# Token rows that carry their own number, slot and weights in a two-expert layer

**Trace summary.** How to read it: one execution, slowest core, us unless ns; L and a number is a source line. 1 busy time by engine, 2 the same in 40 slices (tenths; PEclk the granted TensorE clock), 3 DMA queues, 4 the chain that set the end, 5 groups by cost and what they waited for, 6 DMA issues and landing times.

```text
span 3284.5 us, 82893 instructions; the slowest of 8 cores (3219.5 to 3284.5 us)
## 1 busy us (share of the span) xinstructions
PE 3044.4 (93%) x33903; PEld 1875.9 (57%) x34274; DVE 637.1 (19%) x1105; ACT 2207.3 (67%) x2481; POOL 546.7 (17%) x581
## 2 busy tenths in 40 slices
PE   5689988899999999999999998889999999999998
PEld 3455544454555555555555554446777777766766
DVE  6721111111111111111111103343111111111111
ACT  6789988899999999999999999881111111111111
POOL 1000341000000000000000010113333333323322
PEclk9799999999999999999999999999999999888889
DMA  9956547977756655655655640114727764666210
GB/s 278 289 174 201 176 83 104 145 125 141 141 120 150 137 123 142 154 127 143 143 114 140 149 142 34 65 55 133 174 59 179 180 139 95 169 173 166 58 19 1
DMA packets 151385, 438.42 MB, mean 133 GB/s; under 512 B 85360, under 2 KB 85568, under 8 KB 112496
## 3 DMA queue, kind: packets, MB, share of 16 engines
q0 software_dynamic: 76256, 266.88, 36.8%
q1 hardware_dynamic: 74768, 166.21, 18.6%
HBM read 651.08 MB, written 174.67 MB: 251 GB/s over the span
## 4 chain that ended last, share of the span: by engine, by line
PE 63%; ACT 24%; issue 7%; DVE 3%; DMA 2%; SPq 0%; DVEq 0%; another core or an unknown queue 0%; POOLq 0%; POOL 0%; ACTq 0%
ACT pt L935 24%; PE psA L856 21%; PE psB L731 12%; PE psA L713 11%; PE psB L877 5%; PE psV L643 3%; PE psK L635 3%; PE psV L877 3%; PE psK L877 2%; DMA xst<-x 2%; PE psK L639 1%; PE psV L789 1%; PE psK L789 1%; ACT xnTs L905 0%; DVE cx L1235 0%
## 5 line engine op out<-in xcount | busy, mean ns | idle before, releaser
L935 ACT ACTIVATE pt<-psA 128x1024 bf16<-128x1024 f32 x2048 | 1911.9, 1048 | 99.6 <-PE psA L713 81.1
L731 PEld LDWEIGHTS psB<-vx,pt 128*128 128x128 bf16 x16384 | 617.8, 98 | 519.8 <-issue 519.5
L731 PE MATMUL psB<-vx,pt 128*128 128x65 bf16 x16384 | 867.7, 196 | 43.3 <-issue 22.3
L713 PE MATMUL psA<-qt,kt 64*128 64x512 bf16 x4096 | 807.8, 389 | 76.3 <-ACT pt L935 30.0
L856 PE MATMUL psA<-xtb,ring 128*128 128x256 bf16 x5888 | 692.4, 284 | 3.3 <-DVE hidb L1336 3.3
L856 PEld LDWEIGHTS psA<-xtb,ring 128*128 128x128 bf16 x5888 | 598.5, 102 | 98.6 <-issue 6.2
L972 ACT ACTIVATE silb<-psA 128x512 f32<-128x512 f32 x184 | 109.8, 597 | 558.4 <-PE psA L856 558.4
L713 PEld LDWEIGHTS psA<-qt,kt 64*128 64x128 bf16 x4096 | 202.2, 93 | 434.2 <-issue 346.6
L562 POOL DMA_INDIRECT ring<-wsc,widx x276 | 276.0, 1000 | 637.3 <-PE psA L856 361.8
L643 PE MATMUL psV<-wqkv,xnTs 128*128 128x128 bf16 x4096 | 369.4, 221 | 3.8 <-issue 3.5
L635 PE MATMUL psK<-xnTs,wqkv 128*128 128x512 bf16 x785 | 286.7, 401 | 19.6 <-DVE kt L998 9.3
(11 more groups left out here) (178 smaller groups left out, 1161.5 us busy)
## 6 DMA issues: line engine op xcount, KB each, us to landing
xnTs<-xnT SPq DMA_DIRECT2D x91, 1024.0 KB, 7.5
wsc<-gate_up POOLq DMA_DIRECT2D x64, 1024.0 KB, 9.5
xst<-x SPq DMA_DIRECT2D x64, 512.0 KB, 14.2
wsc<-down POOLq DMA_DIRECT2D x32, 1024.0 KB, 10.1
xnT<-xnTs SPq DMA_DIRECT2D x16, 1024.0 KB, 10.6
xs<-zero POOLq DMA_DIRECT2D x1, 11776.0 KB, 49.2
xre<-x SPq DMA_DIRECT2D x16, 512.0 KB, 3.4
out<-outst POOLq DMA_DIRECT2D x16, 512.0 KB, 3.3
```

Source lines behind the costliest of these rows:

```text
L713: mm = E.matmul(psA[:, o:o + 512], kt[p % 2][hh * 64:hh * 64 + 64, kc * 128:(kc + 1) * 128], qt_[p % 2][hh * 64:hh * 64 + 64, qb * 512:(qb ...
L731: mm = E.matmul(psB[:, hh * 512 + j * 65:hh * 512 + j * 65 + 65], pt[:, po:po + 128], vx[p % 2][:, vo:vo + 65], start=(kc == 0 and j == 0) ...
L935: E.activation(pt[:, (g % 4) * 1024:(g % 4 + 1) * 1024], psA[:, (g % 2) * 1024:(g % 2 + 1) * 1024], AF.Exp, bias=EXP_BIAS, scale=0.125).th ...
```

**Starting point.**

| what | value |
|---|---|
| timed runs, median (lowest to highest) | 3460.11 us (3429.76 to 3602.61) |
| profiled execution | 3286.12 us, span 3284.5 us on core 4 |
| spans of the 8 cores | 3219.5 to 3284.5 us |
| median span and mean clock, cores 0-3 / cores 4-7 | 3232.7 us, 0.978 / 3249.7 us, 0.960 |
| TensorE busy / ScalarE busy / GpSimd busy | 93% / 67% / 17% of the span |
| exponentials on ScalarE (L935) | 2048, 1048 ns each: 1911.9 us busy, 99.6 us idle before them |
| clearing `xs` | 1 transfer, 11776 KB, 49.2 us to landing |
| scatters of token rows into `xs` | 32 of 128 rows, landing in 2.8 to 2.9 us, 329 to 453 us on core 4 |
| scatters into `slot` on core 3 | 32, issued from 453.13 to 492.18 us |
| scatters into `slot` on core 4 | 32, issued from 463.14 to 503.33 us |
| transposing loads of `xs` | 23, landing in 5.3 us (median) |

**Task.**

```python
xn = layernorm(x)                                  # x: (2, 8192, 1024)
attn = layernorm(xn + attention(xn, 16 heads of 64)) * gamma + beta
p = softmax(xn @ gate_w)                           # 8 experts
w, e = top_k(p, 2); w = w / sum(w)
ffn = sum over the 2 chosen e: w * ((silu(xn @ gate[e]) * (xn @ up[e])) @ down[e])
out = x + attn + ffn                               # experts 1024 -> 2048 -> 1024
```

**Patch.** A row of `xs` becomes 1056 two-byte elements in place of 1024: the 1024 of the token, then four float32 numbers (token number plus 1, first slot plus 1, and the two weights), then padding. The row scatters thus carry the numbers along, and the table `slot`, its filling, its 32 scatters and its reading are gone. After the rows have arrived, one strided transfer reads the four numbers of every slot, and `slot_table` on VectorE works out token and weight of each slot: the slot compares its own number with the first slot carried, and takes the first or the second weight; an empty slot holds token 0 and is sent past the end. The clearing becomes 23 transfers, one every 8 steps from step 64. The row scatters become one tile (two scatters) every 64 steps, from step 280 to step 1240, between the weight transfers. The transposing loads read the first 1024 elements of each longer row.

```diff
+XR = D + 32
+CLEAR_AT, CLEAR_EVERY = 64, 8
+SPREAD_AT, SPREAD_EVERY = 280, 64
+INFO_AT = SPREAD_AT + SPREAD_EVERY * 16 + 16
...
-    d_xno = nc.dram_tensor("xno", [Q, D], BF16, kind="Internal").ap()
-    d_xs = nc.dram_tensor("xs", [NBK * BT, D], BF16, kind="Internal").ap()
-    d_slot = nc.dram_tensor("slot", [NBK * BT, 2], F32, kind="Internal").ap()
+    d_xno = nc.dram_tensor("xno", [Q, D], U16, kind="Internal").ap()
+    d_xs = nc.dram_tensor("xs", [NBK * BT, XR], U16, kind="Internal").ap()
...
-                    out=xtb[:, (b % 3) * DC * BT:(b % 3 + 1) * DC * BT].rearrange("p (c n) -> p c n", c=DC),
-                    in_=d_xs[b * BT:(b + 1) * BT, :]).then_inc(d_xb[b % 3], 16)
+                    out=xtb[:, (b % 3) * DC * BT:(b % 3 + 1) * DC * BT].bitcast(U16).rearrange("p (c n) -> p c n", c=DC),
+                    in_=d_xs[b * BT:(b + 1) * BT, 0:D]).then_inc(d_xb[b % 3], 16)
...
-                        in_=ctxb[:].rearrange("p (t d) -> p t d", t=TQ)).then_inc(d_xn, 16)
+                        in_=ctxb[:].bitcast(U16).rearrange("p (t d) -> p t d", t=TQ)).then_inc(d_xn, 16)
             next_weights(0)
-            E.wait_ge(v_cst, 2)
-            E.wait_ge(t_s, KC)
-            E.dma_start(out=d_xs.rearrange("(p n) d -> p n d", p=128),
-                        in_=zero[:].unsqueeze(1).to_broadcast([128, NBK * BT // 128, D])).then_inc(d_z, 16)
-            E.wait_ge(v_ro, N_RO)
-            E.wait_ge(d_xn, 16)
-            E.wait_ge(d_z, 16)
-            for t in range(TQ):
-                xo = xown[:, (t % 2) * D:(t % 2 + 1) * D]
-                E.wait_ge(t_s, 2 * KC + 4 * t)
+            for i in range(2):
+                E.memset(xown[:, i * XR + D:(i + 1) * XR], 0).then_inc(g_ex, 1)
+
+            def clear_slots(i):
+
+                if i == 0:
+                    E.wait_ge(v_cst, 2)
+                E.wait_ge(t_s, CLEAR_AT + CLEAR_EVERY * i + 1)
+                E.dma_start(out=d_xs.rearrange("(p n) d -> p n d", p=128)[:, 2 * i:2 * i + 2, :],
+                            in_=zero[:].unsqueeze(1).to_broadcast([128, 2, XR])).then_inc(d_z, 16)
+
+            def load_own(t):
                 if t >= 2:
                     E.wait_ge(d_sx[t % 2], 32 * (t // 2))
-                E.dma_start(out=xo, in_=d_xno[t * 128:(t + 1) * 128, :]).then_inc(d_xo[t % 2], 16)
+                E.wait_ge(d_xn, 16)
+                E.dma_start(out=xown[:, (t % 2) * XR:(t % 2) * XR + D],
+                            in_=d_xno[t * 128:(t + 1) * 128, :]).then_inc(d_xo[t % 2], 16)
+
+            def spread_own(t):
+
+                o = (t % 2) * XR
+                E.wait_ge(t_s, SPREAD_AT + SPREAD_EVERY * t + 1)
+                if t == 0:
+                    E.wait_ge(v_ro, N_RO)
+                    E.wait_ge(d_z, 16 * NBK)
+                    E.wait_ge(v_tk, 1)
+                    E.wait_ge(g_ex, 2)
+                E.tensor_copy(xown[:, o + D:o + D + 8].bitcast(F32), info[:, t, :]).then_inc(g_in, 1)
+                E.wait_ge(g_in, t + 1)
                 E.wait_ge(d_xo[t % 2], 16 * (t // 2 + 1))
                 for idx in (idxa, idxb):
                     E.indirect_dma_start(
                         out=d_xs, out_offset=bass.IndirectOffsetOnAxis(ap=idx[:, t:t + 1], axis=0),
-                        in_=xo, in_offset=None).then_inc(d_sx[t % 2], 16)
-
-
-            E.wait_ge(v_tk, 3)
-            E.dma_start(out=d_slot.rearrange("(p n) o -> p (n o)", p=128), in_=slots[:]).then_inc(d_si, 16)
-            E.wait_ge(d_si, 16)
-            for t in range(TQ):
-                E.wait_ge(t_s, 3 * KC + 4 * t)
-                for k, idx in enumerate((idxa, idxb)):
-                    E.indirect_dma_start(
-                        out=d_slot, out_offset=bass.IndirectOffsetOnAxis(ap=idx[:, t:t + 1], axis=0),
-                        in_=chosen[:, k, t, :], in_offset=None).then_inc(d_sw, 16)
-            E.wait_ge(d_sw, 16 * 2 * TQ)
-            E.dma_start(out=slots3, in_=d_slot.rearrange("(b p) o -> p b o", p=128)).then_inc(d_sl, 16)
-
+                        in_=xown[:, o:o + XR], in_offset=None).then_inc(d_sx[t % 2], 16)
+
+            def load_info():
+
+                for i in range(2):
+                    E.wait_ge(d_sx[i], 16 * TQ)
+                E.dma_start(out=slot_in[:].bitcast(U16).rearrange("p (b o) -> p b o", o=8),
+                            in_=d_xs.rearrange("(b p) o -> p b o", p=128)[:, :, D:D + 8]).then_inc(d_sl, 16)
+
+            load_own(0)
+            load_own(1)
 
             k = 0
-            for p in range(NP - 1):
-                if p and p + 2 < NP:
-                    next_weights(p)
-                while k < NPC and CAST_AT + CAST_EVERY * k < STEPS * (p + 1):
-                    E.wait_ge(t_s, CAST_AT + CAST_EVERY * k + 1)
+            for g in range(NSTEP - STEPS):
+                if g % STEPS == 0 and g and g // STEPS + 2 < NP:
+                    next_weights(g // STEPS)
+                if g >= CLEAR_AT and (g - CLEAR_AT) % CLEAR_EVERY == 0 and (g - CLEAR_AT) // CLEAR_EVERY < NBK:
+                    clear_slots((g - CLEAR_AT) // CLEAR_EVERY)
+                if g >= SPREAD_AT and (g - SPREAD_AT) % SPREAD_EVERY == 0 and (g - SPREAD_AT) // SPREAD_EVERY < TQ:
+                    t = (g - SPREAD_AT) // SPREAD_EVERY
+                    if 1 <= t < TQ - 1:
+                        load_own(t + 1)
+                    spread_own(t)
+                if g == INFO_AT:
+                    load_info()
+                if k < NPC and g == CAST_AT + CAST_EVERY * k:
+                    E.wait_ge(t_s, g + 1)
                     e, sub = k // NPIECE, k % NPIECE
...
+                E.tensor_copy(info[:, :, 1], pmax[:])
                 E.tensor_sub(psm[:], psm[:], pmax[:])
                 E.tensor_tensor(out=by_token(prod), in0=by_token(posm), in1=per_token(pmax),
                                 op=ALU.is_equal).then_inc(v_ro, 1)
                 E.tensor_mul(prod[:], prod[:], routw[:]).then_inc(v_ro, 1)
                 n += 1
                 E.wait_ge(v_ro, n)
-                E.tensor_reduce(chosen[:, 0, :, 1], by_token(prod), AX.X, ALU.add).then_inc(v_ro, 1)
-                n += 1
-                E.wait_ge(v_ro, n)
-                E.tensor_sub(prod[:], routw[:], prod[:]).then_inc(v_ro, 1)
-                n += 1
-                E.wait_ge(v_ro, n)
-                E.tensor_reduce(chosen[:, 1, :, 1], by_token(prod), AX.X, ALU.add).then_inc(v_ro, 1)
-                assert n + 1 == N_RO
+                E.tensor_reduce(info[:, :, 2], by_token(prod), AX.X, ALU.add)
+                E.tensor_sub(rest[:], routw[:], prod[:]).then_inc(v_ro, 1)
+                n += 1
+                E.wait_ge(v_ro, n)
+                E.tensor_reduce(info[:, :, 3], by_token(rest), AX.X, ALU.add).then_inc(v_ro, 1)
+                assert n + 1 == N_RO, n
...
+            def slot_table():
+
+                same_slot = slot_if[:, 0:2 * NBK]
+                part = slot_if[:, 2 * NBK:4 * NBK]
+                empty = slot_if[:, 4 * NBK:6 * NBK]
+                E.wait_ge(d_sl, 16)
+                E.tensor_tensor(out=same_slot, in0=slot_in3[:, :, 1], in1=slotn[:], op=ALU.is_equal)
+                E.tensor_scalar(out=empty, in0=slot_in3[:, :, 0], scalar1=0.0, scalar2=PAST_ROW + 1.0,
+                                op0=ALU.is_equal, op1=ALU.mult).then_inc(v_si, 1)
+                E.wait_ge(v_si, 1)
+                E.tensor_tensor(out=part, in0=same_slot, in1=slot_in3[:, :, 3], op=ALU.mult)
+                E.tensor_tensor(out=slots3[:, :, 0], in0=empty, in1=slot_in3[:, :, 0], op=ALU.add)
+                E.tensor_tensor(out=same_slot, in0=same_slot, in1=slot_in3[:, :, 2], op=ALU.mult).then_inc(v_si, 1)
+                E.wait_ge(v_si, 2)
+                E.tensor_tensor(out=part, in0=slot_in3[:, :, 3], in1=part, op=ALU.subtract)
+                E.tensor_scalar(out=slot_row[:], in0=slots3[:, :, 0], scalar1=-1.0, scalar2=None,
+                                op0=ALU.add).then_inc(v_si, 1)
+                E.wait_ge(v_si, 3)
+                E.tensor_tensor(out=slots3[:, :, 1], in0=same_slot, in1=part, op=ALU.add).then_inc(v_sr, 1)
+
             for g in range(NSTEP):
+                if g == NSTEP - STEPS - 40:
+                    slot_table()
```

More of the change, by code:

```diff
@@ L11 @@
 U8 = mybir.dt.uint8
+U16 = mybir.dt.uint16
 AF = mybir.ActivationFunctionType
@@ L50 @@
 RC_T = RC_I + EXPERTS
-RC_N = RC_T + TQ
-N_RO = 41
+RC_S = RC_T + TQ
+RC_N = RC_S + NBK * BT // 128
+N_RO = 40
 def expert_steps():
@@ L224, in build_program @@
         slots = sb("slots", 4 * NBK, F32)
+        slotn = sb("slotn", 2 * NBK, F32)
         slot_row = sb("slot_row", 2 * NBK, I32)
@@ L271, in build_program @@
         tri = at("tri_s", 256, BF16, ro + 8192)
[L272 to L276, removed]
+        rcon = at("rcon", RC_N, F32, ro + 14336)
+        info = at("info", 4 * TQ, F32, 172608)[:].rearrange("p (t o) -> p t o", o=4)
+        zero = at("zero", XR, U16, ro + 10240)
+        xown = at("xown", 2 * XR, U16, 162816)
```

(34 more changed lines are left out.)

**Forecast.** ScalarE's exponentials in the attention were taken to set the pace, 1911.9 of 3284.5 us. Terms summed to 21 us on core 4 and 46 us on core 3; 40 us was taken, giving 3420 us, range 3360 to 3470.

**Effect.** Faster: a run takes 1.7% less time than it did.

| | before | after |
|---|---|---|
| timed runs, median (lowest to highest), 10 each | 3408.28 us (3241.87 to 3602.61) | 3201.09 us (3194.22 to 3396.19) |
| profiled execution | 3286.12 us | 3201.05 us |
| median span, cores 0-3 / cores 4-7 | 3232.7 / 3249.7 us | 3195.8 / 3176.8 us |

The ratio after to before is 0.9834, 95% interval 0.9800 to 0.9869: 1.7% faster. The medians lie further apart than that because they also hold executions over 1.5% longer than the fastest, seven of ten before and two of ten after, of the kind in which a die is granted a lower clock, while the ratio is taken from the others alone.

A forecast was written before the change was run, and what follows sets the result against it.

The forecast's parts named there:

- The stall: Attention, 453 to 492 us on core 3: while GpSimd issues 32 table scatters, no engine works for 30.19 and 6.27 us.
- a block of the instruction supply: Attention, during the table's scatters: a burst of 4096 eight-byte writes blocks the queue that feeds the engines instructions.
- the base: Whole kernel: the time before, 3460.11 us, median of three timed runs, from which 40 us was taken.
- may stall more: Slowest core: 40 us gain taken, as timed runs are longer than the profiled one and may stall more.
- Removing the scatters: Attention: dropping the table's 32 scatters, store and load gives back 38 us on core 3, 17 us on core 4.
- The spreading of the row scatters: Attention: one pair per 64 steps recovers 5 of the 17 us core 3 lost from 300 to 460 us.
- Clearing in pieces: Attention, 260 to 300 us: clearing in 23 pieces gives back the 3.7 us that core 4 loses.
- The strongest way to the other side: Attention: each spread pair meets weight casts and stalls instructions 5 us; 16 pairs cost 80 us, time 3500 us.
- The longer rows: Rows growing from 2048 to 2112 bytes, 3%, cost nothing.
- the transposing loads from them: Expert stage: loads land in 5.3 us for blocks taking over 40 us each, so their stride doesn't show.
- the four words copied by GpSimd: Four words moved by GpSimd lie off the chain of waits.
- the eight VectorE operations: Eight small VectorE operations lie off the chain of waits.

**Why the prediction was right in its cause and wrong in its time.**

**The main cause.** The change wins because the 32 scatters of eight-byte rows into the slots' table are gone. With the table alone taken out, clearing and row scatters left where they had been, the kernel took 0.9866 of the time before; with the whole change 0.9834; with the 32 scatters put back into the changed kernel 1.0025. What these scatters hold up inside the chip was not shown.

**The stall, read rightly.** The prediction named the stretch in which GpSimd issued these scatters and ScalarE stood still. On core 3 ScalarE was busy 2.05 of 40 us there and 34.93 us after; over 300 to 500 us it won 48.5 us. The prediction took this for a block of the instruction supply. The trace fits but doesn't prove it: one packet of the instruction queue landed in 47 us, against five in 48 us of normal work. The prediction also called the DMA engines almost idle on both cores it named; on core 3 they were 2% busy, but on core 4 44%.

**The failed step: the base.** The prediction took 40 us off 3460.11 us, the median of three timed runs, although the profiled execution had taken 3286.12 us. Those three were long for this kernel: of seven further executions three took 3241.87, 3257.61 and 3264.03 us, 3254.5 us on average, which is the base that the ratio goes with, and eight of ten of the changed kernel took 3194 to 3213 us. Of the 219 us between 3420 us and the measured median of 3201.09 us, the base is 3460.11 - 3254.5 = 206 us; the rest is the gain. The gap between profiled and timed runs should have been read as a spread of the base, and the range carried down to a base near 3255 us.

**The size of the gain.** Forecast: 40 us. The ratio gives 1.66% of some 3255 us, 54 us (43 to 65); in the profiled executions the median span of cores 0 to 3 fell by 36.9 us. So the term was undersized by 14 us. The 40 us was no sum either: the terms made 21 us for core 4 and 46 us for core 3 (46.7 as they are added), and 40 was taken because timed runs "may stall more", which no row showed. That it came near the 54 us is partly luck. Piece by piece:

- Removing the scatters was put at 38 us on core 3 and 17 us on core 4. From 460 to 500 us ScalarE gained 32.9 us and 12.7 us; the weight transfers now run in that stretch, and it is busy for 35 of the 40 us.
- The spreading of the row scatters was put at 5 us of gain. From 300 to 460 us core 3 gained 15.6 us. Of these 8.0 us fell before 420 us, ahead of the table's scatters, and are what spreading can have recovered (with the rows left early and the table gone, cores 4 to 7 of another set lost 7 to 12 us there). The other 7.6 us fell from 420 to 460 us, in which the table's scatters begin at 453 us. From 700 to 1500 us, beside the weight transfers, core 3 then lost 13.4 us, and the kernel with the rows left early was as fast within its interval. So in sum spreading won nothing.
- The prediction counted no loss behind the scatters, and cores 4 and 5 had one. On core 4 from 550 to 700 us ScalarE was busy for 129.95 us before and 148.22 us after, 18.3 us more. Between 500 and 700 us the transfers of gate and up weights landed there in 20.8 us before and 10.0 us after, where core 3 had 10.1 us before. The trace of before shows them bunched on core 4: GpSimd came to them late, issued two at once at 523.65 us and the next ones mostly 7 to 13 us apart up to 657 us, where core 3 issued one per 14 us. With the table alone gone ScalarE was busy in that stretch for 148.79 us on core 4 and 146 us or more on every core, so this loss goes with the table. That the bunching makes it is argued and not tested by itself. It fits the run in which GpSimd was held until each eight-byte pair had landed: after that series, from 700 to 1500 us, core 4 lost another 41.9 us.
- Clearing in pieces was put at 3.7 us on core 4 and gave 39.66 - 36.28 = 3.4 us: right.

**The price feared for the spread row scatters.** The strongest way to the other side was 5 us for each pair that meets the weight transfers. Measured on core 3: 13.4 us over the 12 to 13 pairs of 700 to 1500 us, about 1 us a pair. Over the whole kernel each half of the chip took some 10 us more than with early row scatters, in another set of executions. For eight-byte pairs the fear would have been right: put behind the row pairs, they cost 6 to 8 us of ScalarE each and made the kernel 3.5% slower than before. It is thus the carrying of the numbers in the rows that pays; a spread table would have lost.

**What is only partly explained.** Two things were behind the scatters' cost. The first is an unbroken series, one scatter each 1.25 us. From 420 to 500 us it cost core 4 37.5 us, and with a wait for each pair 0.9 us; over the whole of each series it was 37.4 us and 15.3 us. Row size does not matter for it on core 4 (36.0 us lost with 2112-byte rows), but cores 2 and 3 did not stall with these. The second is eight-byte pairs beside weight transfers, which make all transfers slow: the DMA engines were 97% busy at 96 GB/s on core 3 with a pair after each of the first 16 weight transfers. Which resource is held in either case was not measured; that it is the supply of instructions in the first stays an inference.

**What did not matter.** The longer rows and the transposing loads from them show no cost in the expert stage, where they are read: it took core 3 1013 us before and 1007 us after. With the table gone and rows of 2112 bytes scattered early, the kernel had the whole gain within its interval, so the longer rows, the four words copied by GpSimd and the eight VectorE operations cost nothing that can be measured in the attention either.

**What to carry to other kernels.**

A side table written by scatters of a few bytes a row can cost more than all the data it describes, here 30 us on one half of the chip and 45 us on the other, against 0 to 12 us a core for the early scatters of the rows themselves: carry the numbers in the rows that move anyway, then read them back with one strided transfer. Look in the profile for stretches in which every engine and the DMA engines are idle at once while one engine issues indirect transfers; that cost is not in any row of busy time. Before spreading such a series out, check what it will run beside, since here the spread series cost 5.2% of the time and the unbroken one 1.9%.

**What the hardware showed that was not expected.**

- 32 scatters of 128 eight-byte rows, issued 1.25 us apart, left core 3 with 2.05 us of ScalarE work in 40 us, while the DMA engines were busy 2%.
- The same 32 in pairs that waited for each other took about 160 us, 8 to 13 us a pair, and cost ScalarE 4 to 26 us in 180 us, depending on the core, where the unbroken series cost 19 to 44 us. A pair of 2048-byte rows landed in 2.8 to 2.9 us before the change.
- Beside 1 MB weight transfers, an eight-byte pair cost ScalarE 6 to 8 us and a pair of 2112-byte rows about 1 us. The Trainium skill, "DMA: Bandwidth & Descriptors", section "Why small descriptors are slow (HBM only)", gives a fixed overhead for each packet and 32 bytes of metadata for each operation. The trace agrees in direction (97% busy at 96 GB/s with eight-byte pairs, 61% at 138 GB/s without), but 1024 small packets filled only 1.8% of the engines' time in the stall, so that overhead by itself doesn't account for the loss.
- Weight transfers stay slow for a long time once GpSimd comes to them late: 20.8 us to land in place of 10 on core 4 before, the DMA engines 96% busy from 550 to 700 us at 153 GB/s, where core 3 moved 138 GB/s with 57%.
- The same unbroken series hits the cores unevenly: eight-byte rows added to the changed kernel cost cores 0 to 3 14 to 21 us and cores 4 to 7 38 to 44 us from 420 to 500 us; with 2112-byte rows cores 2 and 3 lost nothing there, cores 0 and 1 17 and 22 us, and cores 4 to 7 36 to 48 us. In the profile of the kernel before it is cores 0 to 3 that stall longer: they work 34 to 40 of the 80 us, cores 4 to 7 58 to 62 us. So one core's loss says little about another's.
